# One-time splitting of weights, moved among the first slots of a fused attention and tree-FFN kernel

**Trace summary.** How to read it: one execution, slowest core, us unless ns; L and a number is a source line. 1 busy time by engine, 2 the same in 40 slices (tenths; PEclk the granted TensorE clock), 3 DMA queues, 4 the chain that set the end, 5 groups by cost and what they waited for, 6 DMA issues and landing times.

```text
span 1004.4 us, 43567 instructions
## 1 busy us (share of the span) xinstructions
PE 980.4 (98%) x14486; PEld 912.2 (91%) x14486; DVE 781.4 (78%) x3405; ACT 847.2 (84%) x3049; POOL 623.8 (62%) x909
## 2 busy tenths in 40 slices
PE   5799999999999999999999999999999999999997
PEld 4699999999999999999999999999999999999996
DVE  4788787888787887787878777878877877877864
ACT  4788888888888888888888888888888888888883
POOL 1566666666666666666666666666666666566663
PEclk9899999999999999999999999999999999999999
DMA  4000000000000000000000000000000000000000
GB/s 136 7 8 14 7 12 6 11 11 11 6 11 6 11 11 11 6 12 6 11 11 11 6 11 6 11 11 11 6 12 6 11 11 11 6 10 7 6 8 12
DMA packets 23504, 12.46 MB, mean 12 GB/s; under 512 B 4592, under 2 KB 22768, under 8 KB 23408
## 3 DMA queue, kind: packets, MB, share of 16 engines
q1 hardware_dynamic: 23408, 11.55, 4.8%
HBM read 7.35 MB, written 4.19 MB: 11 GB/s over the span
## 4 chain that ended last, share of the span: by engine, by line
PE 94%; DVE 2%; ACT 2%; issue 1%; DMA 1%; SPq 0%; DVEq 0%; ACTq 0%
PE ps_s L333 16%; PE ps_s L346 16%; PE ps_w L418 9%; PE ps_t L287 8%; PE ps_x L396 8%; PE ps_o L396 6%; PE ps_t L288 6%; PE ps_t L289 6%; PE ps_x L287 5%; PE ps_x L289 4%; PE ps_x L288 4%; PE ps_w L458 2%; PE ps_x L448 2%; ACT p_sb L753 1%; PE ps_w L426 1%
## 5 line engine op out<-in xcount | busy, mean ns | idle before, releaser
L863 POOL TENSOR_TENSOR p_sb<-p_sb,inv 128x256 f32<-128x256 f32 (+1 forms) x512 | 413.6, 829 | 341.0 <-DVE inv L581 341.0
L753 ACT ACTIVATE p_sb<-p_sb,low 128x128 f32<-128x128 f32 (+1 forms) x1024 | 456.0, 452 | 31.9 <-DVE low L590 30.8
L590 DVE CUSTOM_DVE_ANT_0 p_sb<-ps_s,mask 128x128 f32<-128x128 f32 (+1 forms) x1024 | 298.8, 352 | 118.5 <-PE ps_s L333 95.2
L346 PE MATMUL ps_s<-ident,p_sb 128*128 128x128 f32 x1536 | 209.3, 273 | 0.0
L333 PE MATMUL ps_s<-qk 64*64 64x256 f32 (+3 forms) x4096 | 200.3, 309 | 0.3 <-ACT qk L765 0.3
L753 ACT ACTIVATION_READ_ACCUMULATOR p_sb<-p_sb,low 128x1 f32 x1024 | 200.5, 196 | 0.0
L396 PE MATMUL ps_x<-pt_sb,v_sb 64*64 64x64 f32 (+2 forms) x2560 | 190.0, 271 | 1.7 <-DVE pt_sb L576 1.1
L396 PE MATMUL ps_o<-pt_sb,v_sb 64*64 64x64 f32 (+2 forms) x2560 | 188.4, 271 | 0.8 <-PE ps_o L396 0.8
L346 PEld LDWEIGHTS ps_s<-ident,p_sb 128*128 128x128 f32 x1536 | 173.9, 140 | 0.5 <-DVE low L590 0.2
L764 ACT ACTIVATE qk<-ps_t,nbq 128x256 f32<-128x256 f32 x256 | 119.7, 468 | 59.2 <-PE ps_t L289 57.9
L396 PEld LDWEIGHTS ps_x<-pt_sb,v_sb 64*64 64x64 f32 x2560 | 153.8, 133 | 10.2 <-issue 7.7
(11 more groups left out here) (89 smaller groups left out, 1766.4 us busy)
## 6 DMA issues: line engine op xcount, KB each, us to landing
xin<-in_x SPq DMA_DIRECT2D x64, 64.0 KB, 2.3
out<-res SPq DMA_DIRECT2D x64, 64.0 KB, 2.1
wqt<-in_wq_t SPq DMA_DIRECT2D x2, 256.0 KB, 3.2
wkt<-in_wk_t SPq DMA_DIRECT2D x2, 256.0 KB, 4.3
wv_f<-in_wv SPq DMA_DIRECT2D x1, 512.0 KB, 6.3
bv_b<-in_bv SPq DMA_DIRECT2D x1, 512.0 KB, 7.9
wo_f<-in_wo SPq DMA_DIRECT2D x1, 512.0 KB, 4.1
lvt<-in_leaf_values_t SPq DMA_DIRECT2D x1, 128.0 KB, 3.0
```

The lines of the kernel that those rows point to most:

```text
L346: last = nc.tensor.transpose(ps_s[p % 2][h][:, n * P:(n + 1) * P], p_sb[p % PBUF][:, h, n * P:(n + 1) * P], ident[:])
L590: last = V.tensor_tensor_reduce(p_sb[p % PBUF][:, h, lo:hi], ps_s[p % 2][h][:, lo:hi], mask[:, lo:hi], 1.0, MASKED, ALU.add, ALU.min, low[ ...
L753: last = A.activation(p_sb[p % PBUF][:, h, lo:hi], p_sb[p % PBUF][:, h, lo:hi], ACT.Exp, bias=low[p % LBUF][:, h, t:t + 1], scale=-1.0, ac ...
L863: last = G.tensor_tensor(s[:, :, lo:hi], s[:, :, lo:hi], r[:, :, t:t + 1].to_broadcast([P, 2, hi - lo]), ALU.mult)
```

**Old kernel.**

| what | before |
|---|---|
| median of 3 runs | 1004.72 us (1004.54 to 1005.63) |
| profiled execution: its time, its span | 1006.19 us, 1004.4 us |
| TensorE busy (PE) | 980.4 us, 98% |
| ScalarE busy (ACT) | 847.2 us, 84% |
| VectorE busy (DVE) | 781.4 us, 78% |
| GpSimd busy (POOL) | 623.8 us, 62% |
| V: rounding on ScalarE, residue on VectorE | 1.06 us at 17.63, 1.22 us at 20.67 |
| out-projection: rounding on ScalarE, residue on VectorE | 1.06 us at 27.36, 1.22 us at 28.46 |
| sum of the output biases on VectorE | 0.28 us at 29.60 |
| leaves: rounding and residue on VectorE | 1.15 us at 37.14, 0.42 us at 38.32 |

**Reference program.**

```python
xn = _layernorm(x, axis=-1)                                   # x: (32, 256, 128)
# attention
Q = einsum('hmd,bsm->bshd', W_Q, xn) + b_Q                    # K, V likewise
QK_masked = where(causal, -inf, einsum('bqhd,bkhd->bhqk', Q, K))
soft = softmax(QK_masked / sqrt(64), axis=-1)
attn = einsum('bhqk,bkhd->bqhd', soft, V)
a = einsum('em,bqe->bqm', W_O, attn.reshape(32, 256, 1024)) + b_O
# tree feed-forward
gate = sigmoid((xn @ Wq.T) @ routers.T)                       # 255 nodes
leaf_prob = product of gate or 1 - gate along each path       # 256 leaves
f = (leaf_prob @ leaf_values) @ Wout_w.T + Wout_b
out = x + a + f
```

**Modification.** V's weights are rounded and split right after the routers', ahead of slot -1, and V's bias gets a semaphore of its own. The out-projection's rounding goes from the end of slot 0 to the end of slot 1, its residue from the end of slot 0 to the end of slot 2, the leaves' split from the end of slot 1 to the end of slot 3. The sum of the output biases stays at the end of slot 0.

```diff
+        loaded_bv = sem("loaded_bv")
...
-            load(bv_b[:], bv.rearrange("h d -> (h d)")[None, :].to_broadcast([P, E]), loaded_v)
+            load(bv_b[:], bv.rearrange("h d -> (h d)")[None, :].to_broadcast([P, E]), loaded_bv)
...
             def split_out_weights():
                 split_weights(wo_hi[:], wo_lo[:], wo_f[:], wo_rounded, wo_split)
+
+            def add_out_biases():
                 dve.wait_ge(loaded_out, 3 * 16)
                 V.tensor_tensor(out_bias[:], bo_b[:], wb_b[:], ALU.add).then_inc(out_bias_made, 1)
...
-                if q == 0:
-                    split_weights(wv_hi[:], wv_lo[:], wv_f[:], wv_rounded, wv_split)
...
                 if q == 0:
+                    add_out_biases()
+                if q == 2:
                     split_out_weights()
-                if q == 1:
+                if q == 3:
                     split_leaf_weights()
...
             split_weights(rw_hi[:], rw_lo[:], ps_w[:, 0:LEAVES], rw_rounded, rw_split)
+            split_weights(wv_hi[:], wv_lo[:], wv_f[:], wv_rounded, wv_split)
+            dve.wait_ge(loaded_bv, 16)
             dve.wait_ge(mask_made, 1)
             run(dve, slot, ROWS)
...
             def round_value_weights():
-                act.wait_ge(loaded_v, 2 * 16)
+                act.wait_ge(loaded_v, 16)
                 A.activation(wv_hi[:], wv_f[:], ACT.Copy).then_inc(wv_rounded, 1)
...
-                if q == FIRST:
-                    round_value_weights()
                 if q == 0:
                     keep_lw()
+                if q == 1:
                     round_out_weights()
...
             round_rw()
+            round_value_weights()
             act.wait_ge(bias_scaled, 1)
```

**Predicted.** TensorE was taken to bind most of the run, ScalarE to become the early limit. Gains of 6.0 us by the end of slot 2, less about 1 us given back, net 5.0: 999.7 us, range 998.0 to 1001.8.

**Effect.** Run time stayed within half a per cent, down by 0.47%.

The changed kernel takes 999.77 us (median of 6 runs, 999.01 to 1000.57) against 1004.48 us before, measured beside it (6 runs, 1003.68 to 1005.63). The ratio is 0.9953, with a 95% interval of 0.9940 to 0.9966. The profiled execution took 1000.57 us, its span is 998.7 us.

A forecast was written before the change was run, and what follows sets the result against it.

The forecast's parts named there:

- TensorE binds past 60 us: Past 60 us TensorE is busy 928.4 of 930 us, so only its idle time and slow clock in the first 50 us count.
- V's early split is worth about 1.4 us: Slot 0: TensorE no longer waits 1.45 us for V's 1.22 us residue, a gain of about 1.4 us.
- The tanh comes 4.5 us sooner: Slot 1: without the out-projection's pieces ahead, the tanh ends 4.5 us sooner; TensorE's wait shrinks from 4.70 to about 1.9 us.
- The stretch at a clock of 0.50 vanishes: Behind slot 1's shortened wait, the 6.0 us at clock 0.50 vanish: about 1.5 us more by slot 2's end, 6.0 in all.
- ScalarE then becomes the limit: Slots 2 and 3: ScalarE, busy 10.13 of 10.50 us, hides most of what the vanished slow clock frees.
- About 1 us is given back in slots 3 and 4: Displaced VectorE pieces of 1.22 and 1.57 us stand ahead of the masks of slots 3 and 4, costing about 1 us.

**Why the prediction was right, and where its reasons were not.**

A slot is the work on four heads. Its time runs from its first scores on TensorE to those of the next slot, and each such time is from one profiled execution; for the unchanged kernel it is the second of two.

The main cause of the gain: in the kernel before, the out-projection's rounding (1.06 us on ScalarE) and its residue (1.22 us on VectorE, which waited 2.20 us for the rounding) stood in the queues ahead of the masks and exponentials of slot 1, though nothing needs them before slot 4. TensorE waited 4.70 us for the tanh behind those exponentials. With both gone from there, slot 1 fell from 11.05 to 6.72 us: the wait is 3.10 us shorter, and the products behind it, now at full clock, take 1.23 us less. The next largest share is V's split, 1.68 us of slot 0.

The kernel took 1003.17 us with V's split moved alone and 1002.92 us with the out-projection's pieces moved alone, against 1004.74 before. Measured from the first scores of slot 0 to those of slot 6, the two gave 1.67 and 2.63 us; together, with the leaves' split put back, 4.31; and with the leaves' split moved as well 5.19. By the slots the parts add up. The medians show somewhat less each time: 1.57, 1.82, 3.54 and 4.71 us.

Step by step:

- *TensorE binds past 60 us, so only its early waits count.* Right: it is busy 927.1 of 930 us there in the changed kernel, 928.4 before.
- *V's early split is worth about 1.4 us.* Right, slightly small: 1.68 us in slot 0, and 1.57 us by the medians when it was moved alone. ScalarE and VectorE stood idle where the pieces went (before: 0.98 us ahead of 14.32 us, and 4.65 us ahead of 18.44 us).
- *The tanh comes 4.5 us sooner and TensorE waits about 1.9 us for it.* Right: counted from the first scores of slot 0, the product behind the tanh starts 4.78 us sooner (11.45 against 16.23 us), and the wait is 1.60 us. The prediction's own terms give 1.6 and not 1.9: the tanh comes 4.5 us sooner and TensorE's products ahead of it 1.4 us sooner, so 4.70 us shrink by 3.1. The saving is from both queues: with only the residue moved, slot 1 took 8.20 us.
- *The stretch at a clock of 0.50 vanishes, and what that frees brings about 1.5 us more by the end of slot 2, 6.0 in all.* This is the step that failed, though its sum did not. The clock did stay at 1.00, and by the end of slot 2 the gain was 6.24 us, 1.46 more than at the tanh. But the clock by itself brought nothing. With the kernel before kept at a clock of 1.00 by idle products in the wait, slot 1 took 1.23 us less and slot 2 then 1.26 us longer, and the whole took 1006.03 us against 1004.74. With the whole change except the leaves' move, the clock was at 1.00 too and the product behind the tanh came 4.80 us sooner, but by the end of slot 2 the gain was 4.89 us, only 0.09 more: slot 2 took 7.79 us instead of 6.42. So what the prediction gave to the clock is kept only if the leaves' split leaves the end of slot 1 as well. The prediction had counted the leaves' move as a cost only, and for the same reason I expected 3.3 us of the out-projection's part alone, which gave 1.82. The leaves' move without the rest was not run; in the unchanged kernel TensorE, at a mean clock of 0.81, is busy 6.53 of the 6.65 us of slot 2, which leaves little for it to gain.
- *ScalarE then becomes the limit and hides most of what the clock frees.* In part. In slot 2 of the changed kernel ScalarE is indeed the fullest engine, busy 6.32 of 6.42 us (the row stands below). The out-projection's rounding, moved there, is 1.05 us of it; what it costs there was not run. The row from which the prediction took ScalarE's 10.13 of 10.50 us begins in the middle of slot 2, though; over all of slot 2 ScalarE was busy 5.47 of 6.66 us before. And in the unchanged kernel with idle products it was another engine that swallowed the gain: ScalarE did nothing from 36 to 38 us, while VectorE was busy 1.97 of 2.00 us, its operations stretched beside GpSimd's (1.15 us for a rounding that takes 0.28 without them).
- *About 1 us is given back in slots 3 and 4, ahead of whose masks the displaced pieces now stand.* Right: slot 3 is 0.41 us and slot 4 0.63 us longer than before, 1.04 together. With the leaves' split put back, slot 4 took 7.66 us, as before. The leaves' pieces were 1.99 us long in slot 4 rather than 1.57.

Slot 2 of the changed kernel (busy of PE, PEld, DVE, ACT, POOL, then granted clock, DMA share, GB/s):

```profile
29.20:35.62 6.42, 5.80 (x66) 4.57 (x65) 5.80 (x24) 6.32 (x23) 4.81 (x7) 1.00 0.08 22
```

The leaves' split in slot 4 of the changed kernel (start, duration, engine, line, operation, tiles, [idle before]):

```profile
42.20 2.30 POOL L895 TENSOR_TENSOR prob<-prob,branch 128x128 f32<-128x128 f32 x3
...
42.75 0.73 DVE L566 CAST lw_hi<-lw 128x256 fp32r<-128x256 f32 x1
...
43.51 1.26 DVE L562 TENSOR_TENSOR lw_lo<-lw,lw_hi 128x256 fp32r<-128x256 f32 x1
...
45.36 0.40 ACT L758 ACTIVATE p_sb<-p_sb,low 128x128 f32<-128x128 f32 x1 [0.70 <-DVE low L593]
```

The exponentials behind it wait 0.70 us for their masks, and that is the give-back of slot 4. In slot 3 they wait 0.83 us (at 38.49 us) behind the out-projection's residue.

So the forecast of 999.7 us met 999.77 us with one share under a wrong name, and that it met it so closely is luck. The net by slots is 5.19 us against 5.0 forecast; the medians differ by 4.71 us. In the profiled executions the changed kernel is 0.87 us longer past slot 6 than the unchanged one (939.89 against 939.02 us), which would cover the difference, but the spread there (939.0 to 940.2 us over all profiles) is as large, and its cause stays open.

**What to carry to other kernels.**

On engines that take their queue in order, a one-time piece costs what stands behind it, not what it lasts: look for the first consumer of the piece and of the work queued after it, and put the piece into an idle time ahead of the loop or as late as its consumer lets it. When a wait is removed, the next piece in line on the same path becomes the limit, so such moves are to be tried together: here moving the out-projection's pieces alone gave 1.8 us, though slot 1 alone fell by 4.3. A stretch at a low clock beside another engine's full queue may cost nothing; filling the wait with idle products tells which it is. And where VectorE looks full, see whether its operations are longer than elsewhere in the same trace: here they were held beside GpSimd's.

**What the runs showed of the hardware that was not expected.**

The leaves' rounding on VectorE, the same 128x256 operation, took 0.28 us where GpSimd was idle (with only the out-projection's residue moved), 1.14 us in the kernel before, beside GpSimd's operation on the branches, and 0.73 us in the changed kernel, beside GpSimd's products of probabilities; the residue after it took 0.42, 0.43 and 1.26 us. From the timeline with only the residue moved:

```profile
32.72 1.04 POOL L882 TENSOR_TENSOR branch<-ones,th 128x512 f32<-128x512 f32 x1
33.76 0.28 DVE L565 CAST lw_hi<-lw 128x256 fp32r<-128x256 f32 x1
34.08 0.42 DVE L561 TENSOR_TENSOR lw_lo<-lw,lw_hi 128x256 fp32r<-128x256 f32 x1
```

and from a second profile of the unchanged kernel:

```profile
35.94 1.04 POOL L878 TENSOR_TENSOR branch<-ones,th 128x512 f32<-128x512 f32 x1
35.99 1.14 DVE L565 CAST lw_hi<-lw 128x256 fp32r<-128x256 f32 x1
37.17 0.43 DVE L561 TENSOR_TENSOR lw_lo<-lw,lw_hi 128x256 fp32r<-128x256 f32 x1
```

In the first the rounding runs undisturbed behind GpSimd's operation; in the second it starts 0.05 us after one and ends 0.15 us after it. The Trainium skill, "SBUF — State Buffer", section "Who interferes with whom", says that VectorE's two-port copies, and its operations with two SBUF inputs where GpSimd's reads SBUF, share a port pair with GpSimd, and that whichever starts first keeps it for its whole instruction. These traces agree: 1.14 us beside a GpSimd operation, 0.28 us without one, and for the residue with its two inputs 1.26 and 0.42 us. Where a small VectorE piece is put decided its length here up to fourfold.

TensorE's granted clock fell to 0.50 of full speed, which is 1.2 of 2.4 GHz, inside the waits of 4.70 us of the unchanged kernel (at about 32.8 and 30.9 us in its two profiles), and with only the out-projection's residue moved at about 31.2 us, after a wait of 2.54 us that had ended at 30.28. It stayed at 1.00 behind the 1.60 us wait of the changed kernel. Stretches of the kernel with only the residue moved (busy of PE, PEld, DVE, ACT, POOL, then granted clock, DMA share, GB/s):

```profile
28.00:30.00 2.00, 0.00 (x0) 0.00 (x0) 0.18 (x1) 2.00 (x9) 2.00 (x3) 1.00 0.00 0
30.00:32.00 2.00, 1.72 (x11) 1.72 (x12) 0.70 (x2) 1.11 (x5) 2.00 (x4) 0.79 0.10 29
32.00:34.00 2.00, 2.00 (x30) 1.43 (x33) 2.00 (x3) 1.44 (x5) 1.76 (x2) 0.50 0.14 40
```

And in the first microseconds the column of the granted clock is not to be trusted alone: from 13 to 19 us of the first profile of the kernel before it reads 1.00, while its 256-column products came every 0.21 us, as they did in the stretch that reads 0.50. In the second profile of the same kernel they came every 0.12 us from about 13.9 us on, in the changed kernel from 13.0 us on, ahead of anything that the change touches there.
